# A two-layer post-norm transformer on eight cores: where layer 0's low parts, the projections' stores and idle TensorE slots are placed

## The chip, the cores and the metric

The kernel runs on the 8 cores of one Trainium2 chip. Each core is one instance of the same program: four sequences of 512 tokens are spread over four pairs of cores, both cores of a pair compute the first layer and the keys and values for the whole sequence, and each the rest for its own 256 tokens. The metric is the time of the slowest core in microseconds (us). A core has TensorE (PE), VectorE (DVE), ScalarE (ACT), GpSimd (POOL) and SyncE (SP), which only issues transfers here, and 16 DMA engines.

## The reference

```python
x = L0_attn_data                                            # (4, 512, 1024)
x = layernorm(x + x @ (L0_attn_weight * block_mask).T)      # 32 x 32 blocks of mask, any entry > 0
x = layernorm(x + ffn(x))        # silu(x Wg) * (x Wu), then Wd; 2752 wide, NF4 codes and scales
x = layernorm(x + attn(x))       # 32 heads of 32, rotary, causal softmax, then wo
x = layernorm(x + lora(x))       # x W + b, and 8 experts of rank 16, weighed by a softmax over q.k
```

All is float32. The kernel writes each operand as a high part (fp32r) and a low part (the operand less its high part), and makes three products of each pair (low x high, high x low, high x high: `PASSES`).

## The kernel before

**Layer 0** (`first_layer`). The weight comes as eight slabs of 128 x 1024 (k = 0 to 7), each with its mask. For one slab ACT sums the mask over 32 x 32 blocks (L412), DVE compares the sums with 0, transposes them in blocks (L505, L508) and multiplies the slab by them (`mask_weight`, L512), ACT rounds it to the high part (`weight_hi`, L416), and POOL subtracts to get the low part (`weight_lo`, L609; semaphore `w_lo`). PE runs over the slabs, and in each over three of the four token tiles and two halves of 512 columns (L649). Tile 3 has its transposes (L642) in two halves, behind slabs 1 and 2, since both use one PSUM bank: the second waits for the first half's low part (`a_lo`). Its products for columns 0 to 511 are partly done ahead, behind slabs 4 to 6; the rest follows the last slab. Four raw slabs and four raw masks are held; the load of a fifth waits for `w_lo`, that of a fifth mask for its sum.

**Decoding** (`Nf4Weights`). The FFN's weights are 65 units of 128 x 1024 codes. A unit takes five ramps on ACT (L255), four operations on DVE (`join_above` L259, `join_below` L264, `join` L270, `apply_scale` L276) and two on POOL (`split`, L283 and L285). A unit needs two rooms for its first and third ramp. The units from 3 on have them in PSUM; units 0 to 2, decoded during layer 0, have them in SBUF. Between the slabs of layer 0, ACT does two ramps each from k = 4.

**After layer 0**: DVE adds the products to x and normalises tiles 0 and 1, ACT writes them, PE transposes, ACT and DVE split; then the same for tiles 2 and 3. Units 0 and 1 of the FFN run first over tiles 0 and 1, then over 2 and 3 (L667, 256 columns); from unit 2 on over all four (512 columns). Unit 3 waits for the first product of gate and up (`prod_ready`, L531), which stands on DVE behind the first operation of unit 6.

**Projections** (`project_qkv`): eight units of queries and keys (0 to 3 queries of 256 tokens, 4 to 7 keys of 512; 48 products each), then four of values (96 products of 256). For each unit PE multiplies (L1033), DVE rotates (L974 to L980), ACT rounds, DVE subtracts (`out_lo`), and SP stores four pieces to memory (L915); then ACT and DVE split the weight two units on (L931, L963) in two halves. SP's queue has, in order: the loads of weights 2 and 3, then for each unit the next load and the unit's four stores, then the value weights, then the loads of the heads (`load_heads`, L772). Head scores (`maxima.scores`, L818) run within the value units.

Each stage is one block; at its end all engines meet. Attention and the output follow.

## Time and profile before

| | us |
|---|---|
| three runs | 795.40, 799.54, 799.73 (median 799.54) |
| the profiled execution | 795.31 |
| its span on the slowest core (core 1) | 793.5 |
| spans of all cores | 779.5 to 793.5 |

| engine | busy us | share of the span |
|---|---|---|
| PE | 709.3 | 89% |
| PE weight load | 580.7 | 73% |
| DVE | 561.5 | 71% |
| ACT | 461.4 | 58% |
| POOL | 300.8 | 38% |

The span is counted on one core, from its first to its last instruction; the run's time also has what lies around it. Busy PE time includes products at a lower clock: the profile's clock row reads 1.0 where the full 2.4 GHz is granted, and about 0.5 at 1.2 GHz. In a timeline a row is start, duration, engine, line, operation, what is written and read, count, and in brackets the idle time ahead of it with its releaser.

### The profile page before, as it was taken

Reading aid. Unit: us, or ns where it says so; the run is one execution under the profiler, and the core shown is the slowest. Engines: PE = TensorE matmul, PEld = TensorE weight load, DVE = VectorE, ACT = ScalarE, POOL = GpSimd, SP = SyncE. Lnnn points to the kernel's source line nnn. Section 1 sums busy time; section 2 is a strip of 40 time slices with the busy share of each in tenths; the row PEclk is TensorE's granted clock in tenths of the full one; section 3 lists DMA queues with packets and bytes.
Section 4 is the critical chain, followed back from the end, with each engine's and each line's share of the span. In section 5 each row is a group of like instructions: output and inputs, shape, how many; then the busy total and the mean of one; then the engine's idle time right before and its main releaser. Section 6 shows DMA issues by size and latency. Waiting matters only on the chain. (4 is left out here: it accounts for less than half of the span.)

```text
span 793.5 us, 10358 instructions; the slowest of 8 cores (779.5 to 793.5 us)
## 1 busy us (share of the span) xinstructions
PE 709.3 (89%) x3982; PEld 580.7 (73%) x3982; DVE 561.5 (71%) x697; ACT 461.4 (58%) x557; POOL 300.8 (38%) x197
## 2 busy tenths in 40 slices
PE   5798679999999999999999958699959899989985
PEld 4676568887787888777888838688958766657864
DVE  3359786998998998998988864656514366655655
ACT  4475575998889989998998423322211244443421
POOL 1432365778777787776656504000000000000110
PEclk9899689999999999999999989989979999999999
DMA  8922353787777777777786324526597165115301
GB/s 272 321 72 60 101 159 104 180 195 183 188 192 191 195 189 188 177 178 200 193 208 169 77 100 146 180 87 210 182 230 152 57 171 145 41 51 199 107 27 53
DMA packets 40753, 121.62 MB, mean 153 GB/s; under 512 B 5216, under 2 KB 10752, under 8 KB 39168
## 3 DMA queue, kind: packets, MB, share of 16 engines
q1 hardware_dynamic: 40640, 120.93, 55.8%
q8 instruction: 31, 0.51, 0.3%
q14 instruction: 18, 0.15, 0.1%
q10 hardware_dynamic: 64, 0.03, 0.0%
HBM read 113.57 MB, written 7.34 MB: 152 GB/s over the span
## 5 line engine op out<-in xcount | busy, mean ns | idle before, releaser
L667 PE MATMUL l_ps<-xT,nf_w 128*128 128x512 f32 (+1 forms) x1080 | 243.8, 389 | 15.4 <-POOL nf_w L285 7.3
L667 PEld LDWEIGHTS l_ps<-xT,nf_w 128*128 128x128 f32 x1080 | 201.6, 196 | 57.6 <-POOL nf_w L285 9.8
L285 POOL TENSOR_TENSOR nf_w<-stage,nf_w 128x1024 fp32r<-128x1024 f32 x65 | 158.1, 2432 | 5.2
L738 PE MATMUL l_ps<-l_inter,nf_w 128*128 128x512 f32 x528 | 124.5, 396 | 0.9 <-POOL nf_w L285 0.9
L255 ACT ACTIVATE l_ps<-nf_code 128x1024 f32<-128x1024 int32 x123 | 120.4, 1010 | 7.1 <-DVE x L517 3.9
L738 PEld LDWEIGHTS l_ps<-l_inter,nf_w 128*128 128x128 f32 x528 | 98.6, 187 | 26.3 <-POOL nf_w L285 2.5
L283 POOL CAST nf_w<-stage 128x1024 fp32r<-128x1024 f32 x65 | 67.6, 1040 | 123.8 <-DVE stage L276 111.4
L1296 POOL TENSOR_TENSOR x<-x,lora_bias 128x1024 f32<-128x1024 f32 x2 | 5.6, 2814 | 257.7 <-PE lora_ps_y L1422 257.7
L264 DVE SCALAR_TENSOR_TENSOR l_ps<-nf_below,l_ps 128x1024 f32<-128x1024 f32 x61 | 74.8, 1226 | 31.6 <-ACT l_ps L255 31.1
L255 ACT ACTIVATE stage<-nf_code 128x1024 f32<-128x1024 int32 x65 | 68.5, 1053 | 31.7 <-DMA nf_code<-in_codes 31.4
L270 DVE SCALAR_TENSOR_TENSOR l_ps<-stage,l_ps 128x1024 f32<-128x1024 f32 x61 | 75.0, 1229 | 6.7 <-DVE l_ps L264 0.5
L1033 PE MATMUL qkv_ps<-xT,wide 128*128 128x256 f32 (+1 forms) x384 | 70.4, 346 | 9.1 <-DVE wide L963 6.0
L259 DVE SCALAR_TENSOR_TENSOR stage<-stage,l_ps 128x1024 f32<-128x1024 f32 x62 | 75.1, 1211 | 2.5 <-ACT l_ps L255 2.5
L276 DVE TENSOR_TENSOR stage<-l_ps,nf_scale 128x1024 f32<-128x1024 f32 x61 | 74.7, 1224 | 2.1
L1033 PEld LDWEIGHTS qkv_ps<-xT,wide 128*128 128x128 f32 x384 | 61.2, 195 | 18.1 <-issue 9.9
L255 ACT ACTIVATE nf_below<-nf_code 128x1024 f32<-128x1024 int32 x65 | 68.1, 1047 | 0.0
L834 DVE TENSOR_REDUCE max_top<-max_ps 128x1 f32<-128x256 f32 x64 | 34.5, 556 | 42.1 <-PE max_ps L803 42.1
L255 ACT ACTIVATE l_ps<-l_ps 128x1024 f32<-128x1024 f32 x61 | 61.5, 1009 | 0.0
L649 PE MATMUL l_ps<-l_w,xT 128*128 128x512 f32 x192 | 50.2, 422 | 5.6 <-POOL l_w L609 5.6
L649 PEld LDWEIGHTS l_ps<-l_w,xT 128*128 128x128 f32 x192 | 38.4, 203 | 16.6 <-issue 7.6
L1046 PE MATMUL qkv_ps<-wide,xT 128*128 128x256 f32 x384 | 50.0, 291 | 0.0
L1046 PEld LDWEIGHTS qkv_ps<-wide,xT 128*128 128x128 f32 x384 | 48.4, 198 | 0.1
(177 smaller groups left out, 899.1 us busy)
## 6 DMA issues: line engine op xcount, KB each, us to landing
nf_code<-in_codes SPq DMA_DIRECT2D x65, 512.0 KB, 5.8
nf_scale<-in_scales SPq DMA_DIRECT2D x130, 256.0 KB, 4.4
stage<-in_qkv_w SPq DMA_DIRECT2D x12, 1024.0 KB, 8.3
k<-between_k SPq DMA_DIRECT2D x24, 256.0 KB, 10.6
l_m_raw<-in_attn_mask SPq DMA_DIRECT2D x8, 512.0 KB, 13.4
l_w_raw<-in_attn_w SPq DMA_DIRECT2D x8, 512.0 KB, 11.9
between_k<-o_rows SPq DMA_DIRECT2D x16, 256.0 KB
stage<-in_o_w SPq DMA_DIRECT2D x8, 512.0 KB, 5.9
```

The source lines that it names most:

```text
L255: a.activation(out, x, ACT.Prelu, bias=bias, scale=scale, alpha=alpha).then_inc(self.ramp_ready, 1)
L259: self.nc.vector.scalar_tensor_tensor(self.value(u), self.value(u), OUTER, self.first(u), ALU.max, ALU.add).then_inc(self.above_ready, 1)
L264: self.nc.vector.scalar_tensor_tensor(self.third(u), self.low(u), LOWER, self.third(u), ALU.min, ALU.add).then_inc(self.below_ready, 1)
L270: self.nc.vector.scalar_tensor_tensor(self.third(u), self.value(u), UPPER, self.third(u), ALU.max, ALU.add).then_inc(self.value_ready, 1)
L276: self.nc.vector.tensor_tensor(self.value(u), self.third(u), self.scale[:, u % 2, :], ALU.mult).then_inc(self.scaled, 1)
L283: self.nc.gpsimd.tensor_copy(slot[:, HI, :], self.value(u)).then_inc(self.w_hi, 1)
L285: self.nc.gpsimd.tensor_tensor(slot[:, LO, :], self.value(u), slot[:, HI, :].bitcast(F32), ALU.subtract).then_inc(self.w_lo, 1)
L649: mm = nc.tensor.matmul(ps[:, t, h * BANK:(h + 1) * BANK], xT[:, wa, kt, t * P:(t + 1) * P], w[:, wb, kt, h * BANK:(h + 1) * BANK], start= ...
L667: mm = nc.tensor.matmul(gate_up[:, m, tokens], w_unit(u, wa, kt), xT[:, wb, kt, tokens], start=(kt == 0 and (wa, wb) == PASSES[0]), stop=( ...
L738: mm = nc.tensor.matmul(gate_up[:, (j + 1) % 2, :], w_unit(u, wa, k), inter[:, wb, c, :], start=(c == 0 and (wa, wb) == PASSES[0]), stop=( ...
L1033: mm = nc.tensor.matmul(ps[:, s, ab, 0:tokens(u)], w[:, s, wa, kt, ab, :], own(tok) if u < QK_GROUPS else tok, start=(kt == 0 and (wa, wb) ...
L1046: mm = nc.tensor.matmul(ps[:, s, t // 2, t % 2 * 2 * P:(t % 2 + 1) * 2 * P], xT[:, wa, kt, t * P:(t + 1) * P], w[:, s, wb, kt].rearrange(" ...
```

## The change

Five things change.

1. In layer 0 the low parts of the weight move from POOL to DVE; the comparison with 0 goes into the multiply, and the sums are spread by a copy on ACT. ACT takes mask sums two slabs ahead. The loads of masks, weights, codes, scales and of x's tile 3 stand in another order.
2. Four units instead of three are decoded early, with rooms in SBUF for all; ramps begin behind slab 2. The transposes of x's tile 3 move behind slabs 5 and 6, their rounding and low parts behind the last slab, and no product of tile 3 is done ahead.
3. Query and key projections alternate (0, 2, 4, 6 queries, 1, 3, 5, 7 keys), and the weights are packed in that order.
4. The stores of queries and keys are issued by POOL. SP's queue has the weights, with the loads of the heads between them.
5. PE gets 24 and 6 products behind the FFN, 5 behind the projections and 11 behind attention whose results nobody reads.

```diff
-        self.early_first = {0: early[0], 1: early[1], 2: early[0]}
-        self.early_third = {0: early[2], 1: early[3], 2: early[4], 4: early[3]}
+        self.early, self.early_first, self.early_third = 4, early[0], early[1:]
...
-    EARLY, HALVES = 3, 2
+    HALVES = 2
+    RAMPS_BEHIND = (0, 0, 2, 2, 2, 3, 3, 3)
+    EARLY = 4
...
                 load_x(0)
-                for k in range(KT):
-                    load_mask(k)
+                load_mask(0)
+                load_weight(0)
+                load_x(1)
+                load_x(2)
+                load_mask(1)
+                load_weight(1)
+                load_mask(2)
+                sp.dma_start(other, other_mask).then_inc(other_loaded, 16)
+                for k in range(2, KT):
                     load_weight(k)
-                    if k == 0:
-                        load_x(1)
-                        load_x(2)
+                    if k + 1 < KT:
+                        load_mask(k + 1)
                     if k == 2:
+                        weights.load_code(sp, 0)
+                    if k == 3:
+                        weights.load_scale(sp, 0)
+                    if k == 4:
                         load_x(3)
-                        sp.dma_start(other, other_mask).then_inc(other_loaded, 16)
-                    if k in (3, 5):
-                        weights.load_code(sp, k // 2 - 1)
-                for u in range(2):
-                    weights.load_scale(sp, u)
+                    if k == 5:
+                        weights.load_code(sp, 1)
+                    if k == 6:
+                        weights.load_scale(sp, 1)
...
+                    act.wait_ge(m_summed, k + 1)
+                    if k >= 2:
+                        act.wait_ge(ones_ready, k - 1)
+                    a.copy(m_bc[:, k % 2, :], m_sum[:, k:k + 1].to_broadcast([P, BLK])).then_inc(blocks_ready, 1)
...
                 x_hi(0)
                 mask_sum(0)
+                mask_sum(1)
                 weight_hi(0)
                 x_hi(1)
                 x_hi(2)
+                mask_sum(2)
+                weight_hi(1)
+                mask_sum(3)
                 ramps_done = 0
-                for k in range(1, KT):
-                    mask_sum(k)
+                for k in range(2, KT):
                     weight_hi(k)
-                    if k in (2, 3):
-                        x_hi(k + 1)
-                    if k >= 4:
-                        for _ in range(2):
-                            weights.ramp(act, *divmod(ramps_done, RAMPS))
-                            ramps_done += 1
+                    for _ in range(RAMPS_BEHIND[k]):
+                        weights.ramp(act, *divmod(ramps_done, RAMPS))
+                        ramps_done += 1
+                    if k + 2 < KT:
+                        mask_sum(k + 2)
+                for n in range(TILES - 1, X_SPLITS):
+                    x_hi(n)
+                act.wait_ge(constants, 1)
...
+                    v.scalar_tensor_tensor(w3, m_one[:, k, :].unsqueeze(2).to_broadcast([P, BLK, BLK]), 0.0, w3, ALU.is_gt,
+                                           ALU.mult).then_inc(w_masked, 1)
...
+                def weight_lo(k):
+                    dve.wait_ge(w_hi, k + 1)
+                    v.tensor_tensor(w[:, LO, k, :], w_raw[:, k % RAW, :], w[:, HI, k, :].bitcast(F32),
+                                    ALU.subtract).then_inc(w_lo, 1)
...
+                for k in range(2, KT):
+                    mask_weight(k)
+                    if k + 1 < KT:
+                        mask_ones(k + 1)
+                    if k == 3:
+                        weights.join_above(dve, 0)
+                    if k == 5:
+                        weights.join_below(dve, 0)
+                    if k == 6:
+                        weights.join_above(dve, 1)
+                    weight_lo(k)
+                    if k == 5:
+                        weights.join(dve, 0)
+                        weights.apply_scale(dve, 0)
+                weights.join_below(dve, 1)
+                weights.join(dve, 1)
+                weights.apply_scale(dve, 1)
+                weights.join_above(dve, 2)
+                for n in range(TILES - 1, X_SPLITS):
+                    x_lo(n)
+                weights.join_below(dve, 2)
+                weights.join(dve, 2)
...
-                turns_after = {1: last, 2: last + 1}
-                ahead = {4: (0,), 5: (1,), 6: (2, 3)}
+                turns_after = {5: last, 6: last + 1}
...
+                def keep_busy(n):
...
+                    for _ in range(n):
+                        nc.tensor.matmul(gate_up[:, 0, :], inter[:, HI, 0, 0:P], inter[:, HI, 0, :], start=True, stop=True)
...
+                keep_busy(24)
...
+                keep_busy(6)
...
-        tokens = lambda u: OWN if u < QK_GROUPS else SEQ
+        of_keys = lambda u: u % 2 == 1
+        tokens = lambda u: SEQ if of_keys(u) else OWN
...
-                load(2)
-                load(3)
-                for u in range(QK_UNITS):
-                    if u >= 2:
-                        load(u + 2)
-                    dst = q_out if u < QK_GROUPS else k_out
-                    sp.wait_ge(out_lo, 2 * u + 2)
-                    for comp in range(2):
-                        for ab in range(2):
-                            sp.dma_start(dst[comp, u % QK_GROUPS, :, ab],
-                                         o[:, u % 2, comp, ab, 0:tokens(u)].bitcast(F32)).then_inc(stored[u % 2], 16)
-                for u in range(QK_UNITS + 2, UNITS):
+                def load_group_part(n):
+                    for s in range(2):
+                        sp.wait_ge(stored[s], (n * HEADS_PER_LOAD // GROUP + 1) * 64)
+                    load_heads(sp, n, q_out, k_out, q_sb, k_sb, maxima.loaded[n])
+                part_behind = {5: 0, 7: 1, 9: 2, 10: 3, 11: 4}
+                for u in range(2, UNITS):
                     load(u)
-                for s in range(2):
-                    sp.wait_ge(stored[s], QK_UNITS // 2 * 64)
-                for n in range(HEAD_SLOTS):
-                    load_heads(sp, n, q_out, k_out, q_sb, k_sb, maxima.loaded[n])
+                    if u in part_behind:
+                        load_group_part(part_behind[u])
...
+                for u in range(QK_UNITS):
+                    dst = k_out if of_keys(u) else q_out
+                    for ab in range(2):
+                        pool.wait_ge(out_lo, 2 * u + ab + 1)
+                        for comp in range(2):
+                            pool.dma_start(dst[comp, u // 2, :, ab],
+                                           o[:, u % 2, comp, ab, 0:tokens(u)].bitcast(F32)).then_inc(stored[u % 2], 16)
+                for s in range(2):
+                    pool.wait_ge(stored[s], QK_GROUPS * 64)
...
+                for _ in range(5):
+                    nc.tensor.matmul(ps[:, 0, 0, :], xT[:, HI, 0, 0:P], xT[:, HI, 0, :], start=True, stop=True)
...
+                for _ in range(11):
+                    nc.tensor.matmul(flat(ps_k[:, 0, 0:2, :]), k_i[:, 0:P], k_i, start=True, stop=True)
```

On DVE, within layer 0, the rows around slabs 5 and 6 were (L512 is the masking of a slab, L259 and L264 are decoding, `l0_ps` the mask's ones):

```order
L505 TENSOR_SCALAR l0_m_bc<-l0_m_sum 128x32 [waits l0_m_summed]
L508 STREAM_TRANSPOSE l0_ps<-l0_m_bc 128x32 [waits l0_blocks_ready]
L512 TENSOR_TENSOR l0_w_raw<-l0_w_raw,l0_ps 128x1024 [waits l0_w_loaded1,l0_ones_ready]
L259 SCALAR_TENSOR_TENSOR stage<-stage,l0_spare 128x1024 [waits nf4_ramp_ready]
L505 TENSOR_SCALAR l0_m_bc<-l0_m_sum 128x32 [waits l0_m_summed]
```

and are now, from slab 7 to the add of tiles 0 and 1 (L538 is the low part of a slab, L521 that of x's tile 3):

```order
L533 SCALAR_TENSOR_TENSOR l0_w_raw<-l0_ps,l0_w_raw 128x1024 [waits l0_w_loaded3,l0_ones_ready]
L538 TENSOR_TENSOR l0_w<-l0_w_raw,l0_w 128x1024 [waits l0_w_hi]
L264 SCALAR_TENSOR_TENSOR l0_spare<-nf4_below,l0_spare 128x1024 [waits nf4_ramp_ready]
L270 SCALAR_TENSOR_TENSOR l0_spare<-stage,l0_spare 128x1024 [waits nf4_below_ready,nf4_above_ready]
L276 TENSOR_TENSOR stage<-l0_spare,nf4_scale 128x1024 [waits nf4_scale_loaded1,nf4_value_ready]
L259 SCALAR_TENSOR_TENSOR stage<-stage,l0_spare 128x1024 [waits nf4_ramp_ready]
L521 TENSOR_TENSOR xT<-l0_ps,xT 128x4x128 [waits l0_a_hi] x2
```

The low parts came to DVE, and those of x's tile 3 now stand behind slab 7 and four decoding operations. PE's second half of that tile's transposes stands behind slab 6 and waits for the first of these two.

On SP, in the projections, the queue read (L915 stores, L902 loads a weight):

```order
L902 DMA stage<-in_qkv_w 128x2048 x2
L915 DMA between_q<-o_rows 8x16x256 [waits qkv_out_lo]
L915 DMA between_q<-o_rows 8x16x256 x3
L915 DMA between_q<-o_rows 8x16x256 [waits qkv_out_lo]
L915 DMA between_q<-o_rows 8x16x256 x3
L902 DMA stage<-in_qkv_w 128x2048 [waits qkv_w_lo]
```

and reads now (L943 loads a weight, L811 loads heads):

```order
L943 DMA stage<-in_qkv_w 128x2048 x2
L943 DMA stage<-in_qkv_w 128x2048 [waits qkv_w_lo] x2
L811 DMA q<-between_q 32x4x256 [waits qkv_stored1,qkv_stored0]
L811 DMA k<-between_k 32x4x512
L811 DMA q<-between_q 32x4x256
```

The stores are gone from it, the weights of units 4 and 5 follow at once, and the first heads stand behind the latter.

## Rows read from the trace of the kernel before

**Rows 1.** The cores: us from first to last instruction, mean granted TensorE clock.

```profile
core 1: 793.5 us, clock 0.962
```

**Rows 2.** Waits, core 1: us in total, times, longest us.

```profile
PE max_ps L818 <- DMA k<-between_k: 9.1, 1, 9.1
```

**Rows 3.** By stage: length, busy per engine, PEclk, DMA share, GB/s.

```profile
20.00:40.00 20.00, 15.77 (x58) 12.49 (x59) 7.90 (x11) 8.94 (x14) 8.55 (x4) 0.83 1.01 318
...
711.30:715.20 3.90, 0.00 (x0) 0.00 (x0) 2.94 (x4) 0.56 (x2) 0.00 (x0) 1.00 0.01 3
715.20:718.70 3.50, 3.44 (x9) 2.69 (x10) 2.71 (x4) 2.61 (x4) 0.00 (x0) 0.53 0.21 13
```

**Rows 4.** Timeline of k = 6, layer 0: start, us, engine, line, operation, [idle <-releaser].

```profile
45.34 1.04 ACT L412 ACTIVATE l_m_raw<-l_m_raw 128x1024 f32<-128x1024 int32 x1
...
46.98 1.22 DVE L512 TENSOR_TENSOR l_w_raw<-l_w_raw,l_ps 128x1024 f32<-128x1024 f32 x1
...
48.24 1.05 ACT L416 CAST l_w<-l_w_raw 128x1024 fp32r<-128x1024 f32 x1 [1.77 <-DVE l_w_raw L512]
...
49.36 2.40 POOL L609 TENSOR_TENSOR l_w<-l_w_raw,l_w 128x1024 fp32r<-128x1024 f32 x1 [3.35 <-ACT l_w L416]
```

**Rows 5.** Mask 1's load: timeline, and issue to landing of that one.

```profile
3.07 0.58 SPq L376 DMA_DIRECT2D l_m_raw<-in_attn_mask  x1
...
DMA to landing us min/median/max: 11.4/11.4/11.4
```

**Rows 6.** Timeline, layer 0 and the FFN's start.

```profile
14.04 5.18 PE L649 MATMUL l_ps<-l_w,xT 128*128 128x512 f32 x18
...
57.69 12.83 PE L649 MATMUL l_ps<-l_w,xT 128*128 128x512 f32 x54
...
78.61 1.22 DVE L259 SCALAR_TENSOR_TENSOR stage<-stage,l_spare 128x1024 f32<-128x1024 f32 x1
...
85.16 2.37 ACT L121 ACTIVATE x<-x,l_ln_small 128x1024 f32<-128x1024 f32 x2 [0.20 <-DVE l_ln_small L115]
...
95.17 8.56 PE L667 MATMUL l_ps<-xT,nf_w 128*128 128x256 f32 x48 [2.36 <-DVE xT L521]
...
113.39 0.68 DVE L531 TENSOR_TENSOR l_prod<-l_act_g,l_ps 128x512 f32<-128x512 f32 x1
...
114.22 12.09 PE L667 MATMUL l_ps<-xT,nf_w 128*128 128x512 f32 x45 [3.34 <-DVE l_prod L531]
```

**Rows 7.** Timeline: a POOL and a DVE operation that overlap.

```profile
55.13 2.41 POOL L609 TENSOR_TENSOR l_w<-l_w_raw,l_w 128x1024 fp32r<-128x1024 f32 x1 [3.37 <-ACT l_w L416]
...
55.20 3.43 DVE L270 SCALAR_TENSOR_TENSOR l_spare<-stage,l_spare 128x1024 f32<-128x1024 f32 x1
```

**Rows 8.** Timeline, between FFN and projections.

```profile
476.40 5.49 PE L758 MATMUL l_ps<-ident,x 128*128 128x128 f32 x32 [9.24 <-DVE x L127]
...
481.13 3.49 DVE L603 TENSOR_TENSOR xT<-l_ps,xT 128x1024 fp32r<-128x1024 f32 x3 [0.46 <-ACT xT L490]
```

**Rows 9.** Timeline, projections of queries and keys.

```profile
484.95 11.74 PE L1033 MATMUL qkv_ps<-xT,wide 128*128 128x256 f32 x96 [3.07 <-PEq L367]
...
503.92 0.58 SPq L902 DMA_DIRECT2D stage<-in_qkv_w  x1
...
514.73 46.66 PE L1033 MATMUL qkv_ps<-xT,wide 128*128 128x512 f32 x192 [5.53 <-DVE wide L963]
...
528.79 0.69 DVE L974 TENSOR_TENSOR qkv_rot<-qkv_ps,qkv_k_table 128x512 f32<-128x512 f32 x1 [6.79 <-PE qkv_ps L1033]
...
534.14 3.35 SPq L915 DMA_DIRECT2D between_k<-o_rows  x4
...
534.37 2.36 DVE L963 TENSOR_TENSOR wide<-stage,wide 128x1024 fp32r<-128x1024 f32 x2 [0.26 <-ACT wide L931]
...
539.67 0.69 DVE L974 TENSOR_TENSOR qkv_rot<-qkv_ps,qkv_k_table 128x512 f32<-128x512 f32 x1 [2.94 <-PE qkv_ps L1033]
```

**Rows 10.** Timeline: value products behind the first head score.

```profile
592.01 4.85 PE L1046 MATMUL qkv_ps<-wide,xT 128*128 128x256 f32 x24
```

More of the change, by code:

```diff
@@ L696, in _ @@
                         turn_x(turns_after[kt])
-                    for k in ahead.get(kt, ()):
-                        l0_products(last, 0, k)
-                for k in range(4, KT):
+                for k in range(KT):
                     l0_products(last, 0, k)
```

82 lines of the change are left out of this document (35 added, 47 removed).

## The prediction

> **What bounds the kernel now.** I read the cores first [rows 1]: core 1 is the slowest, at 793.5 us, and all views below are of it unless another is named. Its execution took 795.31 us, so 1.8 us lie outside the span. The three runs stand at 795.4, 799.54 and 799.73 us: the profiled execution is 4.2 us below their median. TensorE (PE) is busy for 89% of the span, so the question in each stage is when PE waits, for whom, and at which clock it goes on. The list of waits [rows 2] gives the longest one that the change touches: 9.1 us until the first heads have come back from memory. The timeline has two more: 5.53 us ahead of the first key unit [rows 9], and 3.34 us ahead of the FFN's full pace [rows 6]. The table by stage [rows 3] shows a second cost: after 3.9 us without PE work (711.3 to 715.2) the granted clock is 0.53, half of 2.4 GHz, for the next 3.5 us.
>
> Layer 0 is a chain by k. ScalarE (ACT) sums the mask, VectorE (DVE) masks the weight (1.22), ACT rounds it (1.05), GpSimd (POOL) subtracts (2.40), and PE may begin [rows 4]. POOL's starts at 49.36 and 55.13 give 5.77 us a k [rows 4, 7]. One k takes PE 18 products; 54 took 12.83 us at most 0.238 each [rows 6]. The FFN behind it lives on a DVE chain: its full pace begins with the product at 113.39 [rows 6].
>
> **The change, layer 0.** Low parts move from POOL (2.40) to DVE (1.22 for a form of the same size), eight of them; the comparison of the mask moves into the multiply; mask sums run two k ahead; decoding starts at k = 2 instead of 4, and unit 3 joins the early ones. I wrote down both engines' order from the rows' durations, starting from when data land. Transfers take the same bytes and are already the limit: the share of the 16 DMA engines is 1.01 from 20 to 40 us [rows 3].
>
> - ACT now takes mask 1 before it rounds weight 0. That mask was issued at 3.07 and landed 11.4 us later [rows 5], at 14.5. So weight 0 is rounded at 16.0, and its products start near 18.4 instead of 14.04 [rows 6].
> - Then ACT sets the pace. Of the 5.77 us, 2.90 lie between mask sum and rounding (48.24 - 45.34), with DVE's part inside; the other 2.87 are the rounding and two ramps. The new order needs those 2.87, a mask sum of 1.25 and its copy of some 0.3: 4.5 us a k, 5.4 with a third ramp of 0.95. This gives low parts ready near 24.5 (k=1), 28.1, 32.9, 37.1, 42.7 (k=5).
> - The decoding joins have both inputs in SBUF, and there DVE and POOL hold each other up: the join at 55.20 took 3.43 us instead of 1.22, beginning 0.07 us after a POOL subtraction, and ended 1.1 us after it [rows 7]. Unit 0 is scaled at 45.2, so POOL splits it from 45.3 to 48.8, and the join of unit 1 waits 2.0 us. k=6 becomes ready at 51.2, k=7 at 54.7 (before: 57.5).
> - PE now stands where it did not. The second half of tile 3's transposes, behind k=6, waits for the fourth `a_lo`, and this low part of x now stands on DVE behind the whole k loop and four decoding operations: 54.7 + 4 x 1.25 + 0.7 = 60.3. PE is through with k=6 at 55.4: a new stall of 5 us. The old order had these transposes behind k=2, where nothing was late.
> - After it PE has 66 products left (k=7, and both halves of tile 3, no part of which is now done ahead): 66 x 0.226 = 14.9, and about 2 more at the low clock after the stall. It ends near 78, before at 57.69 + 12.83 = 70.5 [rows 6].
> - Tiles 0 and 1 are turned and split by 82.7 (transposes 1.1, high 1.0, two low parts of 1.25). Tiles 2 and 3 take an add (1.2), the normalisation (5.4, from the join's end at 79.8 to 85.16 [rows 6]), three joins of unit 3 (3.7), then low, transpose, high, low (4.7): the second halves start at 97.8 (before 95.17).
> - From there DVE has 10 operations to the first product, before 13, since unit 3 is joined: 97.7 + ten at 1.25, the product's 0.7, and 1.7 for the table load and silu on ACT, which hold the ramps behind them: 112.6. Before it ended at 114.07. Gain 1.5 us. The wait of 3.34 ahead of 114.22 shrinks below 1 us, which saves about 1.5 us of low clock.
>
> Layer 0 and the head of the FFN together: **+3 us**. Bounds: if weights come free of locks and the stall costs only itself, +13 (the DVE chain moves up by both); if the low clock lasts and the locks strike twice more, -6. I take a value near the middle because each part is nearest to a row of its own kind. The FFN behind is PE's own work, and its decoding is paced by it through freed slots: nothing more changes there.
>
> **The FFN's end.** 24 products (5.4 us) go into a wait of 9.24 us [rows 8]. No work is queued behind them that could start earlier. The 32 transposes took 5.49 us, with DVE's low parts ending at 484.62; at full clock ACT's chain would end 0.8 us earlier. 3.8 us of idle time remain, about as much as gave a low clock in [rows 3]. I take +0.8, bounds 0 and 1.
>
> **Projections.** Before, four query units (11.74 us for 96 products, two units, so 5.87 each) come first, then four key units at 10.88 (539.67 - 528.79) [rows 9]. SP had the load of unit 4's weight behind eight stores that wait for `out_lo`, and issued it at 503.92; PE stood 5.53 us until 514.73 for its low part, then ran slowly: the first key unit took 13.97 us (to 528.7), 3.1 over its pace. In the new order query and key units alternate, and stores leave SP for POOL. Loads then wait for nothing but their slot. What becomes late next is the split: from a key unit's end to its successor's first low half pass 6.8 us (528.79 to the first half of 534.37), but a query unit covers only 5.87. So units 3, 5 and 7 each wait 1.0 us. Sum: 4 x 5.87 + 4 x 10.88 + 3.1 = 70.1, against 76.4 before (484.95 to 514.73 + 46.66 = 561.4; the last product's end is modelled, so I take 76.2). **+6.1 us**, bounds 3 and 9 (the waits larger, or none).
>
> A POOL-issued DMA has no row here. SP took 3.35 us for four such stores [rows 9], 0.84 each. Each pair of units lasts 16.7 us and brings 8 stores, so anything up to 2.1 us per store is hidden behind products. I cost it at nothing; if that cover is gone, see below. The SP queue is freed of waits for `out_lo`, but each group of head loads now waits on `stored`, ahead of the next weight; with two units between, these waits have passed.
>
> The Trainium skill (DMA: Bandwidth & Descriptors, "Issuing engines are not separate DMA queues") says that starting transfers from several engines saves only the sequencer's time of starting them. By it the sum would keep only the 5.1 us of the other parts, and the time would be about 794. What would make this kernel gain all the same is the wait in an in-order queue, seen in rows 9; the sum goes by that row.
>
> **Head loads.** Ten head scores run within the value projections. Their loads were issued after all stores and weights, and PE stood 9.1 us [rows 2]. The 24 products behind took 4.85 us [rows 10], against 2.9 at 0.122 each. Now head groups are loaded behind weights 5 and 7, some 40 us before use. 9.1 + 1.9 + 0.6 for the slow first score: **+11.6**, bounds 0 (loads still late) and 11.6.
>
> **The last two fillers.** Five products behind the projections: 1.1 us in a gap of 1.2, -0.3. Eleven behind attention: 2.5 us in a gap of 4.0. The gap left is 1.5 us, shorter than the 3.07 after which PE started at 484.95 at full pace [rows 9]; the slow stretch of 3.5 us at 0.53 goes away, which is 8 products at 0.2 us more each: +1.6, bounds 0 and 1.6.
>
> **Sum.** 3 + 0.8 + 6.1 + 11.6 - 0.3 + 1.6 = 22.8, and 795.3 - 22.8 = 772.5 on the profiled execution's scale, 776.7 on the median's. I say 775.
>
> **Rivals.** *Layer 0 pays in full.* The start of products follows the earlier low parts, and the stall is short. For it: 5.77 against 4.5 us per k. Against it: the stall above has no cover. 775 - 10 = 765. Chance 0.18.
>
> *Layer 0 costs.* The stall at tile 3, cold products and locks lose 6 to 9 us net. 775 + 10 = 785. Chance 0.15.
>
> *POOL's stores are slow* (the other side). Place: outputs of unit u+2 wait for the stores of u. It decides from 2.1 us per store; 32 stores at x us cost 32x - 67, and the heads come late with them. At 3.4 us that is 42, more than all gains: 775 + 17.7 + 42 - 6, about 815 to 830. For it: POOL needs twice DVE's time for the same subtraction (2.40 [rows 4]). Against it: a store moves the same bytes as SP's at 0.84, and POOL has no other work there. Chance 0.04. The Trainium skill (SBUF — State Buffer, "SBUF: two separate sides") has DVE operations that use the shared port keep POOL from writing descriptors, which would make such stores slow; that DVE and POOL lock each other, rows 7 show, for stores no run here does.
>
> *The move does nothing* but shift the waits (heads are still late, since memory is the limit). 775 + 17 = 792 to 798. Chance 0.05.
>
> The likeliest case holds 0.58, with a range of its own of 768 to 782. The range for 8 in 10 reaches to the two layer-0 cases: 762 to 787. What a measurement can tell from no change is about 1%, 8 us. Faster by more: 0.93; within it: 0.03; slower: 0.04.
>
> **What would show it.** In the new profile: PE's wait of about 5 us near 55 us, ended by DVE's low part of x; the first FFN product near 112; PE waits of about 1 us ahead of key units and none over 2; no wait for between_k ahead of the first head score; clock 1.00 just behind attention. Wrong would be: stores on POOL over 2 us each, a wait for `stored` on ACT, or product 0 outside 104 to 120 us.

## The result, and the profile after

The changed kernel takes 790.4 us (median of 7 runs, 787.3 to 804.6). The ratio to the kernel before is 0.9894, with a 95% interval of 0.9849 to 0.9939: about 8 us, 1.1% faster. I had said 775 us, 24 us faster. The direction was right and the size was not. Ratios here leave out the runs in which one half of the chip ran at a lower clock, for every kernel alike.

The cores after (us from first to last instruction, mean granted TensorE clock); it is core 5 now that ends last, and [rows 1] is its counterpart:

```profile
core 1: 778.4 us, clock 0.971
...
core 5: 788.6 us, clock 0.969
```

Two cores can't be compared stage by stage, since memory delays one core here and another there. So I took the same nine points of PE's timeline on all eight cores of both kernels and averaged them:

| stage | before | after | gain | forecast |
|---|---|---|---|---|
| start to the first product of FFN unit 3 | 114.9 | 114.0 | 0.9 | 3 (with what follows at low clock) |
| to the last down product | 348.1 | 345.3 | 2.8 | (in the line above) |
| to the transposes behind the FFN | 9.0 | 11.0 | -2.0 | 0 |
| to the first query product | 8.9 | 8.2 | 0.7 | 0.8 |
| to the first value product | 74.5 | 79.4 | **-4.9** | **6.1** |
| to the last value product | 67.4 | 59.7 | 7.7 | 11.6 |
| to attention | 1.2 | 1.6 | -0.4 | -0.3 |
| attention | 84.6 | 85.0 | -0.4 | 0 |
| to the end | 78.3 | 76.8 | 1.5 | 1.6 |
| sum | 787.0 | 780.9 | 6.0 | 22.8 |

The lines of after in layer 0 and at the FFN's start (timeline of core 5), against [rows 6] and [rows 7]:

```profile
18.45 22.94 PE L684 MATMUL l_ps<-l_w,xT 128*128 128x512 f32 x90 [3.13 <-DVE l_w L538]
...
47.15 1.20 DVE L259 SCALAR_TENSOR_TENSOR stage<-stage,l_spare 128x1024 f32<-128x1024 f32 x1
47.16 3.40 POOL L285 TENSOR_TENSOR nf_w<-stage,nf_w 128x1024 fp32r<-128x1024 f32 x1
...
48.27 3.37 DVE L538 TENSOR_TENSOR l_w<-l_w_raw,l_w 128x1024 fp32r<-128x1024 f32 x1
...
51.79 5.96 PE L684 MATMUL l_ps<-l_w,xT 128*128 128x512 f32 x18 [3.26 <-DVE l_w L538]
...
60.73 1.08 PE L677 MATMUL l_ps<-ident,x 128*128 128x128 f32 x4 [2.97 <-DVE xT L521]
61.46 17.61 PE L684 MATMUL l_ps<-l_w,xT 128*128 128x512 f32 x66
...
99.12 13.66 PE L702 MATMUL l_ps<-xT,nf_w 128*128 128x256 f32 x72 [2.36 <-DVE xT L547]
113.90 16.34 PE L702 MATMUL l_ps<-xT,nf_w 128*128 128x512 f32 x71 [1.12 <-DVE l_prod L557]
```

The reader sees the forecast chain: products start at 18.45 (said 18.4), a low part of 1.22 us takes 3.37 beside a POOL operation, PE waits at tile 3's transposes for DVE's low part of x (2.97 us, said 5), layer 0 ends at 79.1 (said 78), the second halves begin at 99.1 (said 97.8), and the wait for the product is 1.12 instead of 3.34 (said below 1). The rows from 47.15 to 48.27 can be read as one after another: POOL's subtraction begins 0.01 us behind a DVE operation of 1.20 us with both inputs in SBUF and ends 1.00 us late; DVE's low part begins while POOL is at it, and ends 1.08 us after POOL, less than its own 1.22.

In the projections (same core, PE's timeline, against [rows 9]) the surprise is the last key unit:

```profile
488.37 22.64 PE L1078 MATMUL qkv_ps<-xT,wide 128*128 128x256 f32 x144 [1.33 <-PEq L370]
512.25 16.92 PE L1078 MATMUL qkv_ps<-xT,wide 128*128 128x512 f32 x96 [1.24 <-DVE wide L997]
530.40 16.91 PE L1078 MATMUL qkv_ps<-xT,wide 128*128 128x512 f32 x96 [1.24 <-DVE wide L997]
555.85 13.79 PE L1078 MATMUL qkv_ps<-xT,wide 128*128 128x512 f32 x48 [8.54 <-DVE wide L997]
```

The waits of 1.24 us ahead of units 3 and 5 are the 1.0 us of the forecast. The 8.54 us ahead of unit 7, and its 13.79 us where a key unit takes 10.88 (the granted clock was 0.50 until 560), are not. Behind it stand ACT and POOL. First ACT's rounding of outputs, which waits until stores have landed, one of the signs of being wrong that I had named; then the stores on POOL:

```profile
536.17 0.71 ACT L973 CAST o_rows<-qkv_rot 128x256 fp32r<-128x256 f32 x2 [6.23 <-DMA between_q<-o_rows]
536.79 1.99 ACT L965 CAST wide<-stage 128x1024 fp32r<-128x1024 f32 x2
552.36 1.14 ACT L973 CAST o_rows<-qkv_rot 128x512 fp32r<-128x512 f32 x2 [13.58 <-DMA between_k<-o_rows]
```

```profile
528.54 0.60 POOL L1054 DMA_DIRECT2D between_q<-o_rows  x1 [4.17 <-issue]
529.14 1.18 POOL L1054 DMA_DIRECT2D between_k<-o_rows  x2
536.40 0.60 POOL L1054 DMA_DIRECT2D between_k<-o_rows  x1 [6.08 <-issue]
547.95 0.60 POOL L1054 DMA_DIRECT2D between_k<-o_rows  x1 [10.95 <-issue]
548.55 1.18 POOL L1054 DMA_DIRECT2D between_q<-o_rows  x2
```

A store keeps POOL for 0.60 us only, far below my limit of 2.1. But after three of them POOL stops, with nothing that the profile can name ("issue"), for 4 to 11 us here. The store of 536.40 landed after 11.2 us, at 547.6:

```profile
DMA to landing us min/median/max: 11.2/11.2/11.2
```

and the next one went out at 547.95, 0.35 us later. The two before it, issued at 529.14 and 529.73, had landed long before:

```profile
DMA to landing us min/median/max: 7.6/7.6/7.6
```

```profile
DMA to landing us min/median/max: 12.2/12.2/12.2
```

That is at 536.7 and 542.0, and no new store followed either landing. So it is not one slot that comes free with each landing. Read store by store, all eight cores show one pattern: at most three stores are under way, and there are 14 pauses in 32 stores. The eight ahead of stores 4, 8, 12, ..., 32 end 0.34 or 0.35 us after the store just before has landed, with none left under way. The six ahead of stores 11, 15, ..., 31 end 0.31 us after the store three before has landed. From issue to landing a store took 2.5 to 12.2 us. In all, on core 5, POOL's stores stood still for this long (groups of POOL from the transposes to the last value product; last column idle time and its releasers):

```profile
L1054 POOL DMA_DIRECT2D between_q<-o_rows x16 | 9.7, 609 | 28.4 <-issue 27.8 <-DVE o_rows L1019 0.5
L1054 POOL DMA_DIRECT2D between_k<-o_rows x16 | 9.5, 598 | 52.9 <-issue 46.0 <-DVE o_rows L1019 7.0
```

Behind attention the last filler leaves a gap of 1.28 us, and the output starts at full pace, as forecast:

```profile
711.40:715.00 3.60, 2.32 (x11) 1.96 (x11) 2.08 (x5) 2.74 (x5) 0.00 (x0) 1.00 0.03 5
```

### The profile page after: what moved, and what is told of

Read it like the earlier page. It is cut to its first block and busy times, and to the rows that moved or that the text cites. A ratio compares the mean times of both kernels' runs of the same rounds, so it can differ in the third digit from the quotient of the medians.

```text
span 788.6 us, 10464 instructions; the slowest of 8 cores (772.2 to 788.6 us)
## 1 busy us (share of the span) xinstructions
PE 712.6 (90%) x4028; PEld 585.2 (74%) x4028; DVE 562.6 (71%) x697; ACT 461.7 (59%) x565; POOL 300.9 (38%) x221
## 3 DMA queue, kind: packets, MB, share of 16 engines
q0 software_dynamic: 3584, 6.31, 3.0%
## 5 line engine op out<-in xcount | busy, mean ns | idle before, releaser
L702 PE MATMUL l_ps<-xT,nf_w 128*128 128x512 f32 (+1 forms) x1080 | 241.1, 386 | 11.7 <-POOL nf_w L285 5.5
L702 PEld LDWEIGHTS l_ps<-xT,nf_w 128*128 128x128 f32 x1080 | 199.0, 193 | 53.9 <-POOL nf_w L285 8.8
L264 DVE SCALAR_TENSOR_TENSOR l_ps<-nf_below,l_ps 128x1024 f32<-128x1024 f32 x61 | 74.8, 1226 | 35.7 <-ACT l_ps L255 35.6
L255 ACT ACTIVATE stage<-nf_code 128x1024 f32<-128x1024 int32 x65 | 68.5, 1054 | 35.6 <-DMA nf_code<-in_codes 35.2
L1078 PE MATMUL qkv_ps<-xT,wide 128*128 128x512 f32 (+1 forms) x384 | 70.3, 345 | 12.3 <-DVE wide L997 11.0
L259 DVE SCALAR_TENSOR_TENSOR stage<-stage,l_ps 128x1024 f32<-128x1024 f32 x61 | 73.9, 1212 | 4.9 <-ACT l_ps L255 4.8
L973 ACT CAST o_rows<-qkv_rot 128x256 fp32r<-128x256 f32 (+1 forms) x16 | 7.9, 513 | 70.0 <-DVE qkv_rot L1014 34.5
```

What stands on the lines that cost most here:

```text
L255: a.activation(out, x, ACT.Prelu, bias=bias, scale=scale, alpha=alpha).then_inc(self.ramp_ready, 1)
L259: self.nc.vector.scalar_tensor_tensor(self.value(u), self.value(u), OUTER, self.first(u), ALU.max, ALU.add).then_inc(self.above_ready, 1)
L264: self.nc.vector.scalar_tensor_tensor(self.third(u), self.low(u), LOWER, self.third(u), ALU.min, ALU.add).then_inc(self.below_ready, 1)
L702: mm = nc.tensor.matmul(gate_up[:, m, tokens], w_unit(u, wa, kt), xT[:, wb, kt, tokens], start=(kt == 0 and (wa, wb) == PASSES[0]), stop=( ...
L1078: mm = nc.tensor.matmul(ps[:, s, ab, 0:tokens(u)], w[:, s, wa, kt, ab, :], tok if of_keys(u) else own(tok), start=(kt == 0 and (wa, wb) == ...
```

## The experiments

Means over the eight cores of one profiled execution each: "q to v" from the first query to the first value product, "v" the value units. Each ratio is against runs of the kernel before on the same chip; proj_only to fills_only share one chip, fill5_only to heads_late a second, tile3_early and act_next a third, and the changed kernel was not run again beside them.

| kernel | ratio to before, 95% | q to v | v | mean core |
|---|---|---|---|---|
| before | 1 | 74.5 | 67.4 | 787.0 |
| changed | 0.9894 (0.985 to 0.994) | 79.4 | 59.7 | 780.9 |
| proj_only | 0.9952 (0.989 to 1.001) | 80.6 | 60.1 | 784.7 |
| layer0_only | 0.9946 (0.988 to 1.001) | 75.0 | 67.0 | 784.5 |
| sums_moved | 0.9975 (0.992 to 1.003) | 75.2 | 67.5 | 788.5 |
| fills_only | 0.9897 (0.985 to 0.994) | 74.3 | 67.0 | 784.2 |
| fill5_only | 0.9939 (0.990 to 0.998) | 74.4 | 68.5 | 787.5 |
| act_stores | 0.9684 (0.957 to 0.980) | 71.6 | 57.7 | 767.0 |
| sp_stores | 0.9817 (0.971 to 0.993) | 71.2 | 67.8 | 777.9 |
| heads_late | 0.9785 (0.970 to 0.987) | 73.2 | 62.2 | 772.6 |
| tile3_early | 0.9806 (0.975 to 0.986) | 79.7 | 61.8 | 779.3 |
| act_next | 0.9740 (0.967 to 0.981) | 71.2 | 57.0 | 763.1 |

One execution can mislead by a few us, so here is the mean core over all the runs behind the ratios: the kernel before 787.8, 787.8 and 788.3 on those three chips, changed 778.9, proj_only 784.9, layer0_only 782.9, sums_moved 786.6, fills_only 782.8, fill5_only 786.8, act_stores 767.8 (two runs), sp_stores 777.8 (two runs), heads_late 774.6, tile3_early 775.0, act_next 765.9.

### The parts, each alone

**proj_only**: the kernel before with items 3 and 4 of the change (from `of_keys` to the stores by `pool.dma_start`).

> The kernel before with the change's projections alone: alternating units, stores from POOL, head loads between the weights; no product that nobody reads, layer 0 and the FFN as before. Theory (POOL's queue holds stores up): the first value product comes 79 to 81 us after the first query product, as in the changed kernel (mean over the cores 79.4, before 74.5), PE waits 6 to 9 us for one low part late in the key units, and the value units take 59 to 62 us (before 67.4). Net a gain of 2 to 4 us, ratio 0.995 to 0.998. Rival (the projections lose only because layer 0 or the idle products shift the memory traffic of the cores against each other): 70 to 73 us up to the first value product, and a ratio near 0.98.

80.6 and 60.1 us, and PE waited 8.48 us before the last key unit (core 0). The loss belongs to the projections themselves; the rival fell.

```profile
547.13 12.65 PE L1039 MATMUL qkv_ps<-xT,wide 128*128 128x512 f32 x48 [8.48 <-DVE wide L958]
```

**layer0_only**: the kernel before with items 1 and 2 (the pieces of the diff ahead down to `turns_after`, and the two moved lines of sums_moved, below).

> The kernel before with the changes of layer 0 and of early decoding alone (the two small tiles m_sum and m_bc stand behind the large ones in SBUF, as in the changed kernel). Theory: unit 3's products start about 1 us earlier than before, and the down projection runs at 0.2235 us a product instead of 0.228, because its operands lie at other addresses; together 3 to 5 us, of which about 2 are lost again in a longer wait at the FFN's end: ratio 0.995 to 0.998. Rival (the faster products come from elsewhere, as from the idle products): 87 or 88 products in 20 us of the down projection as before, and a ratio of 0.998 to 1.002.

Unit 3 started at 113.0 us in the mean (before 114.9), and the stretch to the last down product took 343.6 (before 348.1): the theory held, with more than the 3 to 5 us that I had named, 6.4. The longer wait at the FFN's end did not come here (9.3 us, before 9.0). In this one execution three cores lost 6 to 18 us of it again in attention.

**sums_moved**: two lines of the diff that I had left out ahead, since I took them for tidying, in the kernel before:

```diff
-        m_sum = sb("m_sum", [P, KT])
-        m_bc = sb("m_bc", [P, 2, BLK])
         ps = ctx.enter_context(nc.psum_tensor("l0_ps", [P, TILES, D], F32))
...
+        m_sum = sb("m_sum", [P, KT])
+        m_bc = sb("m_bc", [P, 2, BLK])
         ln0 = LayerNorm(nc, ctx, "l0_ln", l0_added, TILES)
```

> The kernel before, with nothing changed but the place where the tiles m_sum (32 bytes a partition) and m_bc (256 bytes) are allocated: behind the large tiles instead of ahead of them, so that the FFN's intermediate and others start 288 bytes lower. Theory (address): 90 products in 20 us of the down projection (0.2235 us each) instead of 87 or 88, 2.5 us over its 528 products, ratio 0.996 to 0.999. Rival (an effect of the new order in layer 0 or of the instruction stream): 87 or 88 products as before, ratio 1.000.

The last 48 down products of core 0, before and with the two lines moved (PE's timeline; the second number is the time of the 48):

```profile
451.29 11.45 PE L738 MATMUL l_ps<-l_inter,nf_w 128*128 128x512 f32 x48
```

```profile
447.85 11.18 PE L738 MATMUL l_ps<-l_inter,nf_w 128*128 128x512 f32 x48
```

0.27 us for 48 products, 5.6 ns each, 3 us over 528; the changed kernel has 11.16, and fills_only, with the old addresses, 11.44. With the order of instructions unchanged, only the place of the operands is left as the cause: `l_inter` lies 288 bytes lower in each partition. Why that place is faster, no run shows. Of the 3 us, 1.7 are left in the stretch to the last down product (346.5, before 348.1), and the ratio alone can't be told from 1.

**fills_only**: the kernel before with item 5.

> The kernel before with the products that nobody reads alone (24 and 6 behind the FFN, 5 behind the projections, 11 behind attention). Theory: the stretch from the first output product to the end shrinks by 1.5 us (mean 78.3 to 76.8), the transposes behind the FFN run at full clock and save under 1 us, nothing else moves: ratio 0.996 to 0.999. Rival (they delay what stands behind them, or the clock stays low all the same): ratio 1.000 to 1.003.

The parts are as said: the stretch to the end 76.5 us (before 78.3), the transposes' stretch 7.8 (8.9). But the ratio is 0.990, as large a gain as the whole change's, where I had named 0.996 to 0.999. The mean core ended 5.0 us earlier, the slowest 8. A part of this is in the tail. In the runs behind the ratio, 12 of 128 cores of the kernel before had a mean clock below 0.95, and of fills_only 0 of 72. What such a core does is seen in layer0_only, whose attention begins like that of before, 1.23 us after the last value product (stretches of PE on core 7: length, busy, granted clock, DMA share, GB/s):

```profile
605.00:616.00 11.00, 9.16 (x72) 1.00 0.01 2
616.50:640.00 23.50, 22.71 (x121) 0.54 0.49 141
640.00:657.00 17.00, 17.00 (x108) 0.50 0.32 70
```

Attention took 102.8 us there instead of 84.6, and the metric is the slowest core. The gap alone does not decide: proj_only has it, without the products, and none of its 32 cores was below 0.95.

**fill5_only**: of item 5 only the 5 products between the projections and attention.

> The kernel before with only the 5 products that nobody reads between the projections and attention, 1.3 us in a gap of 1.2. All four sets of such products together shortened the cores by 5.0 us in the mean, and no core fell below a mean clock of 0.95 (before 12 of 128 did). Theory (the gap ahead of attention is what lets the clock of some cores stay low for 10 to 40 us): attention's stretch of 84.6 us is never longer, no core below 0.95, ratio 0.993 to 0.997. Rival (the other sets of products do it, or the wait inside the projections): cores below 0.95 as often as before, ratio 0.999 to 1.002.

0.9939, and no core of 80 below 0.95, against 10 of 80 of the kernel before on the same chip, though 2 of 8 cores still took 86.2 us for attention instead of 84.6. So 5 products in this gap are worth about 5 us of the slowest core, and mostly by the cores that they keep from falling behind, for the mean core gained only 1.0 us. They are no guarantee: in combo2, below, which has them, one core's granted clock was 0.50 from 632 to 648 us, and its attention took 92.3 us.

### Whose queue

**act_stores**: in the changed kernel,

```diff
+                def store(u):
+                    dst = k_out if of_keys(u) else q_out
+                    act.wait_ge(out_lo, 2 * u + 2)
+                    for ab in range(2):
+                        for comp in range(2):
+                            act.dma_start(dst[comp, u // 2, :, ab],
...
                     if u + 2 < UNITS:
                         split_hi(u + 2)
+                    if u < QK_UNITS:
+                        store(u)
...
-                            pool.dma_start(dst[comp, u // 2, :, ab],
```

> The changed kernel with the 32 stores of queries and keys issued by ScalarE instead of GpSimd, four behind the split of the weight two units on; everything else as changed. Theory (GpSimd's queue lets only some three stores be under way, and issues the next one 0.3 to 0.4 us after an earlier one has landed): PE's waits of 6 to 9 us before the last key unit and ScalarE's waits of 15 us for stored outputs go away, the projections of queries and keys take 70 to 72 us (changed kernel 79.4 in the mean over cores) and the value units 56 to 57 us (59.7). Core spans 11 us shorter than the changed kernel's in the mean, ratio to the kernel before near 0.976. Rival (the memory itself is slow when stores, weights and head loads run together): 77 to 80 us, values 59 to 62, ratio 0.989.

71.6 us, and 13.9 us less in the mean core (11.1 over all the runs behind the ratios, as said). The value units took 57.7, a little over what I had said. The last key unit's wait is 2.36 us at most (here core 5):

```profile
539.92 12.60 PE L1079 MATMUL qkv_ps<-xT,wide 128*128 128x512 f32 x48 [2.29 <-DVE wide L1009]
```

ACT itself still waits for stores, once for 10.0 and once for 3.5 us on this core. So stores land late under this load from ACT's queue too; what POOL adds is that it doesn't start the next ones meanwhile.

**sp_stores**: the same on SyncE:

```diff
+                part_behind = {6: 0, 8: 1, 10: 2}
+                load(2)
+                load(3)
+                for u in range(QK_UNITS):
+                    store(u)
+                    load(u + 4)
+                    if u + 4 in part_behind:
+                        load_group_part(part_behind[u + 4])
+                for n in (3, 4):
+                    load_group_part(n)
```

> The changed kernel with the stores back on SyncE, but in alternating order: for each unit its four stores, then the load of the weight four units on, and head loads behind weights 6, 8, 10 and 11. Theory (GpSimd's queue): as with ScalarE's stores, 70 to 72 us for queries and keys and 56 to 58 us for values, ratio near 0.977. Rival (it is the in-order queue of the kernel before that mattered, and loads behind stores come late again): waits of 3 to 6 us before key units, 73 to 76 us.

71.2 us to the value products: as said, and the rival fell. But the value units took 67.8, not 56 to 58. On core 7 PE waits 10.3 us before a head score:

```profile
PE max_ps L857 <- DVE max_top L873: 10.5, 2, 10.3
```

It is not for the heads. DVE's maxima stand behind its split of the last value weight, and ACT waits for that weight from memory:

```profile
585.61 1.99 ACT L980 CAST wide<-stage 128x1024 fp32r<-128x1024 f32 x2 [9.47 <-DMA stage<-in_qkv_w]
586.68 2.36 DVE L1012 TENSOR_TENSOR wide<-stage,wide 128x1024 fp32r<-128x1024 f32 x2 [10.44 <-ACT wide L980]
```

The load stands in SP's queue behind the last four stores. It was issued at 565.3, 14 us after the first value product (in act_stores 8 to 11), and landed at 585.6, 34 us after it (24 to 27). ACT waits for it for 8 to 10 us on all eight cores. So the in-order queue does cost something in this order, only later than the rival had it. How much is its late issue and how much the head loads beside it, no run tells.

**heads_late**: POOL's stores, and all head loads behind the last weight:

```diff
-                    if u in part_behind:
-                        load_group_part(part_behind[u])
+                for n in range(HEAD_SLOTS):
+                    load_group_part(n)
```

> The changed kernel with stores on GpSimd, but all head loads behind the last value weight, as before. It tells what the head loads among the weights and stores cost the stores. Theory (GpSimd's queue alone): stores still wait for landings, queries and keys take 76 to 79 us, and the value units lose what the early head loads had given, 64 to 68 us: ratio 0.998 to 1.002. Rival (the head loads made the stores slow): queries and keys 70 to 72 us, ratio 0.986 to 0.990.

Neither: 73.2 us, and a faster kernel than the changed one (mean core 774.6 against 778.9). POOL has its 14 pauses still, but they sum to 56 to 62 us a core instead of 70 to 75, since the landings come sooner without head loads beside them. They mostly fit behind the products. PE waits 1.9 to 4.9 us for the heads. The loss needs both, late landings and a queue that stops at three.

**pool_split**: each of POOL's stores cut in two by partitions:

```diff
+                            for part in range(2):
+                                pool.dma_start(dst[comp, u // 2, part * GROUP // 2:(part + 1) * GROUP // 2, ab],
+                                               o[part * P // 2:(part + 1) * P // 2, u % 2, comp, ab,
```

> The changed kernel, with each of GpSimd's 32 stores cut into two of half the partitions: 64 stores, the same bytes and rows. If the number of stores under way is what GpSimd's queue limits: waits behind every third or fourth store, so about twice as many, each shorter, with the stream of stores no faster; first value product 80 to 88 us after the first query product (79.4 in the changed kernel). If it is the number of rows or bytes under way: the same bytes between two waits (six or seven stores), 78 to 81 us. If neither, and vector operations keep GpSimd from issuing: the waits fall under vector operations and not 0.3 to 0.4 us behind landings.

98.6 to 103.4 us on the eight cores (78.1 to 81.1 in the changed kernel), and 22 or 23 pauses for 64 stores where there were 14 for 32 (waits of POOL on core 2: in total, times, longest):

```profile
POOL between_q L1055 <- issue: 47.6, 11, 9.5
POOL between_k L1055 <- issue: 46.1, 12, 8.6
```

Again never more than three are under way, though each has half the bytes: the number of stores is what is limited, or something that goes with it. Each store has 112 packets, whole (3584 for 32) or half (7168 for 64), so the limit may be of packets. My 80 to 88 us was too low: the pauses became only a fifth shorter each (on core 2 in the mean 4.1 us instead of 5.1). Every pause of every core, here and in the changed kernel, ends 0.31 to 0.35 us behind a landing, so vector operations do not set them. There is no ratio for this kernel.

### Layer 0, and a better kernel

**tile3_early**: in the changed kernel,

```diff
-                for n in range(TILES - 1, X_SPLITS):
-                    x_hi(n)
+                    if k == KT - 2:
+                        x_hi(TILES - 1)
+                x_hi(TILES)
...
+                    if k == KT - 2:
+                        x_lo(TILES - 1)
...
-                for n in range(TILES - 1, X_SPLITS):
-                    x_lo(n)
+                x_lo(TILES)
```

> The changed kernel (stores on GpSimd) with the first half of tile 3's rounding and low part moved behind slab 6, nothing else. Layer 0's last product ends at 73 to 75 us instead of 79.4, and unit 3 starts 1.5 to 3 us earlier, as in the two kernels that had this move and ScalarE's stores. If this move brings the clock of 0.81 behind the FFN's start, it shows in half of the cores here too, and the ratio is 1.00 or above; if not, ratio 0.985 to 0.988.

Layer 0 ends at 74.3 us (changed 79.4), the stretch to unit 3 is 37.7 (34.6), so unit 3 starts 2.0 us earlier, as said: the stall had no cover, and DVE's chain behind takes 3.1 of the 5.1 us back, which is half of what the rival of combo_act, below, says. The clock of 0.81 did not come. The ratio of 0.9806 is lower than what I had named; the mean core gained 3.9 us over the changed kernel, more than these 2.0, and the rest is not explained.

**combo_act** and **combo2**: this with ScalarE's stores; combo2 also loads the second projection weight one unit of the FFN earlier.

> The changed kernel with the stores on ScalarE, and in layer 0 the first half of tile 3's rounding and low part moved from behind the whole loop to behind slab 6, so that PE's second half of the transposes finds it done. Theory (that wait of 3.0 to 4.6 us is uncovered, and what follows moves up with it): layer 0's last product ends at 74 to 75.5 us instead of 78.0 (mean with ScalarE's stores), the products of unit 3 start 3 us earlier, ratio to the kernel before 2 to 3 us lower than with ScalarE's stores alone, near 0.970. Rival (the vector engine's chain behind layer 0 sets the start of unit 3 anyway): last product earlier, but the stretch to unit 3 longer by as much (37 to 38 us instead of 34.8).

> As the last one, and in addition the load of the second projection weight starts one unit of the FFN earlier (it needs only the slots that unit 63 leaves), ahead of the first. Theory (the wait ahead of the last transposes is 8.6 us where the weights land early and up to 11.5 where they land late, since the vector engine splits them ahead of the last sums): 8.6 to 9.5 us in nearly all cores, mean 9.0 instead of 9.8 to 11.0, ratio lower by 0.001 to 0.002. Rival (the load is late because memory is busy at that point, not because it is issued late): 9.8 to 11 us as before.

Layer 0 ended at 73.0 and 72.2 us (said 74 to 75.5), the wait ahead of the transposes was 8.6 on all cores of combo2, and the cores with the full clock ended at 757 to 771. But six cores of the one and four of the other spent some 150 to 160 us at a lower clock, most of them in the FFN (PE on core 2 of combo_act):

```profile
120.00:270.00 150.00, 150.00 (x574) 0.82 0.54 162
```

574 products instead of 663, 20 us lost: combo_act 0.9941 (0.987 to 1.001), for combo2 there is no ratio. pool_split, which ran beside them on the same chip and has neither edit, shows it too (574 products at 0.82 on core 1). In act_next, below, and in tile3_early, both on another chip, it is absent (core 2 of act_next):

```profile
120.00:270.00 150.00, 150.00 (x663) 1.00 0.66 186
```

So neither edit alone brings it, and it comes without either. Whether that chip does it, or what else, stays open, and the ratio of combo_act tells nothing of its edits.

**act_next**: act_stores, and the second weight earlier:

```diff
-                sp.wait_ge(weights.w_lo, UNITS)
-                for u in range(2):
+                for u in (1, 0):
+                    sp.wait_ge(weights.w_lo, UNITS - u)
```

> The changed kernel with the stores on ScalarE and the second projection weight loaded one unit of the FFN earlier; layer 0 as in the changed kernel. Undisturbed cores should end near 764 to 767 us (with ScalarE's stores alone 767 in the mean), the wait ahead of the FFN's last transposes is 8.6 us in nearly all cores (mean 9.0 or less instead of 9.8 to 11.0). On the stretch at a granted clock of 0.81 that lasted about 160 us in half of the cores of the two kernels with tile 3 moved: if the move in layer 0 brings it, it is absent here and the ratio is 0.966 to 0.970; if being faster through the FFN's end and the projections brings it, it is here too and the ratio is 0.985 to 0.990.

The wait ahead of the transposes was 8.7 us in the mean (changed 11.0), and cores ended at 758.6 to 768.7. The ratio of 0.9740 is above the 0.966 to 0.970 that I had named, and its interval begins at 0.967. With act_stores (0.9684, from two runs) it is the best version; the two can't be told apart by ratio.

## Why the prediction was wrong

**Stores on POOL: the step that failed.** The prediction costed them at nothing, "anything up to 2.1 us per store is hidden", by the 0.84 us of a store on SP. I had asked what one issue costs its engine, and it costs 0.60. What counts is how many may be under way: POOL has at most three, more than half of its pauses end only when none is left, and landings take 3 to 12 us. On core 5 its 32 stores so took 99 us from the first issue to the last, 3.2 us each, over the 2.1 that I had reckoned as hidden. The rival named the place rightly, outputs of unit u+2 waiting for the stores of u; I gave it 0.04, and judged it by what an issue costs. The term came out as -4.9 instead of +6.1, 11.0 us off. 7.8 of them go with the queue (79.4 against 71.6 with ACT's stores). 1.7 are that I counted from core 1's 76.2 us, where the mean core had 74.5. The last 1.5 are the new order itself, 71.6 where I had said 70.1. Its other steps came about as said: alternation, 1.2 us ahead of units 3 and 5, no wait for weight 4. A lock between DVE and POOL is not what ends these pauses: the longest ended at 547.95, 0.35 us behind a landing, when DVE had been idle since 545.5. The page that I weighed for it (the Trainium skill, SBUF — State Buffer, "SBUF: two separate sides") is borne out by POOL's and DVE's operations of 3.4 us in layer 0, both as long as if each had waited for the other engine's operation to end, and does not explain the stores. The other page (the Trainium skill, DMA: Bandwidth & Descriptors, "Issuing engines are not separate DMA queues") has the choice of engine save only the sequencer's time. Here the measurement decides otherwise: the same stores make the projections 8 us longer from POOL than from ACT.

**Head loads: right in kind, too large.** Said 11.6, measured 7.7. The wait for `between_k` is gone. The last weights' low parts come 0.3 to 4.4 us late into the value units behind the delayed outputs. With ACT's stores the units take 57.7, 9.7 less than before, which is still below the 11.6.

**Layer 0 and the FFN's head: right in sum, with luck.** Said +3. Unit 3 starts 0.9 us earlier (said 1.5), and the products behind it save 1.6 us of low clock: 45 products took 12.09 us from 114.22 [rows 6], now 71 take 16.34 from 113.90; at full pace (178 in 40 us, 0.225 each) they would take 10.1 and 16.0. Together 2.5. Terms were off in both directions: I let PE finish k=6 at 55.4, it finished at 57.75, since after 3.26 us of waiting 18 products took 5.96 us. The stall behind it was 2.97 us, not 5, and its end at 60.7 is the one forecast (60.3). The lock that I put on a decoding join struck the low part of slab 6.

**The FFN's body: a term that was missing.** I said "nothing more changes there". 528 down products run 5 to 6 ns faster each, 2.6 to 3 us, by an address (sums_moved). Waits for memory on cores 5 and 7 took part of it back in this execution.

**The FFN's end: missed.** Said +0.8. The low clock's part came (0.7), but the stretch to the transposes grew by 2.0: the next weights are late, so DVE splits them ahead of the last sums. act_next, which loads one of them earlier, has 8.7 us there on every core. That they are late because TensorE is through earlier is not shown: layer0_only is through 2.6 us earlier than the changed kernel and has 9.3.

**The fillers: right in place, wrong in worth.** The mean gains are as said (-0.4 and 1.5 us). What they are worth to the slowest core, about 8 us in fills_only, I could not see in one profiled execution in which no core fell. The parts alone (0.995, 0.995 and 0.990) sum to 2.0%, the whole is 1.1%; with intervals of some 0.6% on each part the two can't be told apart.

## What to carry to other kernels

Before moving transfers to another queue, ask how many it lets be under way, not what an issue costs: with landings of 3 to 12 us, at most three at a time were too few for four stores a unit beside other loads. When the metric is the slowest of several cores, a gap of a microsecond ahead of a long dense stage can cost far more than itself, and one profiled execution need not show it. Read every moved allocation in a diff as a change of the code that uses it.

## What was not expected of the hardware

- A gap of 1.23 us ahead of attention was followed on one core by some 40 us at half clock (layer0_only, 616.5 to 657 us); with 5 products in that gap none of 80 cores had a mean clock below 0.95 (before, on the same chip, 10 of 80).
- Operands 288 bytes lower in SBUF: 11.18 us instead of 11.45 for 48 products with 512 columns.
- GpSimd's stores: never more than three under way, 14 pauses in 32 stores and 22 or 23 in 64. Eight of the 14 last until none is under way.
- DVE and POOL hold each other up for a low part too: 3.37 us instead of 1.22 for DVE behind a POOL operation, which took 3.40 instead of 2.40 behind a DVE operation begun 0.01 us before it.
